# Separate q and k, paired 64-row scores and a new order of work in the second attention of a gated two-layer transformer block

### What is the reference?

```python
def _L1_xattn_ref(q, k, v, Wq, Wk, Wv, Wo, bo, mask):
    DIM = 128
    HEADS = 16
    DIM_HEAD = 64
    SCALE = DIM_HEAD ** (-0.5)
    ...
    qh = split_heads(q @ Wq)
    kh = split_heads(k @ Wk)
    vh = split_heads(v @ Wv)
    dots = jnp.einsum('bhid,bhjd->bhij', qh, kh) * SCALE
    mask_value = -jnp.finfo(dots.dtype).max
    dots = jnp.where(mask[:, None, None, :], mask_value, dots)
    causal = jnp.triu(jnp.ones((n, n), dtype=bool), k=1)
    dots = jnp.where(causal[None, None, :, :], mask_value, dots)
    attn = jax.nn.softmax(dots, axis=-1)
    out = jnp.einsum('bhij,bhjd->bhid', attn, vh)
    out = out.transpose(0, 2, 1, 3).reshape(b, n, h * d)
    return out @ Wo + bo
...
x = x + jnp.tanh(g_xattn[0]) * _L0_xattn_ref(_layernorm(x), ctx_1024, ctx_1024, ...)
x = x + jnp.tanh(g_ffn[0]) * _L0_ffn_ref(_layernorm(x), ...)
x = x + jnp.tanh(g_xattn[1]) * _L1_xattn_ref(_layernorm(x), ctx_1024, ctx_1024, ..., mask_BxS2_bf0)
x = x + jnp.tanh(g_ffn[1]) * _L1_ffn_ref(_layernorm(x), ...)
```

### What was edited?

A function of its own replaces the shared one for the second attention. Wq and Wk stay apart: a matmul makes two heads' q (or k) at once, 64 rows each, so a batch has 8 for q and 8 for k where it had 16 with the fused matrices. A head's scores contract over 64 rows; the even heads lie in rows 0 to 63 and the odd ones in rows 64 to 127, and the two of a pair follow each other into two banks. All 16 heads' scores run together into four banks, which afterwards take q, k and v of later batches. The value products of a batch run together too, once all its transposed probabilities are there, into two banks that also take the output and the transposed x. VectorE copies one of the four transposed groups. All 16 batches are written out. The experts phase before no longer multiplies Wq and Wk.

```diff
@@ new function, beside attention_phase
+def attention1_phase(nc, k, w):
...
+        ctxT = [t.sb(f"ctxT{i}", [128, S]) for i in range(4)]
+        xn = [t.sb(f"xn{i}", [128, D]) for i in range(2)]
+        xnT = [t.sb(f"xnT{i}", [128, S]) for i in range(2)]
+        qT = [t.sb(f"qT{i}", [128, HEADS // 2, S]) for i in range(2)]
+        kT = [t.sb(f"kT{i}", [128, HEADS // 2, S]) for i in range(2)]
+        v = [t.sb(f"v{i}", [128, INNER]) for i in range(2)]
+        bias = [t.sb(f"bias{i}", [128, S]) for i in range(2)]
+        probs = [t.sb(f"probs{i}", [128, G, S]) for i in range(2 * U)]
+        low = [t.sb(f"low{i}", [128, G]) for i in range(2 * U)]
+        total = [t.sb(f"total{i}", [128, G]) for i in range(2 * U)]
+        inv = [t.sb(f"inv{i}", [128, G]) for i in range(2 * U)]
+        pT = [t.sb(f"pT{i}", [128, G, S]) for i in range(U)]
+        oT = [t.sb(f"oT{i}", [128, INNER // 128, S]) for i in range(2)]
+
+        sc_ps = [t.ps(f"sc_ps{i}", [128, G, S]) for i in range(U)]
+        t_ps = [t.ps(f"t_ps{i}", [128, G, S]) for i in range(2)]
+        o_ps = [t.ps(f"o_ps{i}", [128, G, S]) for i in range(HALVES)]
+        y_ps, xt_ps = o_ps
...
+        @block.tensor
+        def _(pe):
+            def scores(b):
+
+                pe.wait_ge(q_ready, HALVES * (b + 1))
+                pe.wait_ge(k_ready, HALVES * (b + 1))
+                if b > EARLY:
+                    pe.wait_ge(v_ready, HALVES * (b - EARLY))
+                for half in range(HALVES):
+                    for hh in range(G):
+                        for odd in range(2):
+                            strip, c = slice(64 * odd, 64 * odd + 64), G * half + hh
+                            mm = nc.tensor.matmul(sc_ps[2 * half + odd][:, hh, :], qT[b % 2][strip, c, :], kT[b % 2][strip, c, :],
+                                                  start=True, stop=True)
+                    mm.then_inc(sc_made, 1)
+
+            def turn_probs(b, g):
+                pe.wait_ge(probs_ready, U * b + g + 1)
+                if g >= 2:
+                    pe.wait_ge(pT_ready, 3 * b + g - 1)
+                elif b and g == 0:
+                    pe.wait_ge(pT_ready, 3 * b)
+                elif b:
+                    pe.wait_ge(pT3_ready, b)
+                for hh in range(G):
+                    mm = nc.tensor.transpose(t_ps[g % 2][:, hh, :], probs[U * (b % 2) + g][:, hh, :], k.ident[:, :])
+                mm.then_inc(pT_made, 1)
+
+            def project_out(b):
+                pe.wait_ge(o_ready, HALVES * (b + 1))
+                for c in range(INNER // 128):
+                    mm = nc.tensor.matmul(y_ps[:, 0, :], oT[b % 2][:, c, :], k.wo1[:, c, :], start=(c == 0),
+                                          stop=(c == INNER // 128 - 1))
+                mm.then_inc(y_made, 1)
+
+            def turn_x(b):
+                pe.wait_ge(xn_ready, b + 1)
+                if b >= 4:
+                    pe.wait_ge(o_ready, HALVES * (b - 3))
+                elif b:
+                    pe.wait_ge(xnT_ready, b)
+                nc.tensor.transpose(xt_ps[:, 0, :], xn[b % 2][:, :], k.ident[:, :]).then_inc(xnT_made, 1)
+
+            def project_q(b):
+                pe.wait_ge(xnT_ready, b + 1)
+                for half in range(HALVES):
+                    if b:
+                        pe.wait_ge(masked, U * (b - 1) + half + 1)
+                    for hh in range(G):
+                        at = 128 * (G * half + hh)
+                        mm = nc.tensor.matmul(sc_ps[half][:, hh, :], k.wq1[:, at:at + 128], xnT[b % 2][:, :], start=True, stop=True)
+                    mm.then_inc(q_made, 1)
+
+            def project_k(b):
+                pe.wait_ge(ctx_in[b % 4], 16 * (b // 4 + 1))
+                for half in range(HALVES):
+                    if b:
+                        pe.wait_ge(masked, U * (b - 1) + half + 3)
+                    for hh in range(G):
+                        at = 128 * (G * half + hh)
+                        mm = nc.tensor.matmul(sc_ps[2 + half][:, hh, :], k.wk1[:, at:at + 128], ctxT[b % 4][:, :], start=True, stop=True)
+                    mm.then_inc(k_made, 1)
+
+            def project_v(b):
+                pe.wait_ge(ctx_in[b % 4], 16 * (b // 4 + 1))
+                for half in range(HALVES):
+                    if b + 1 < B:
+                        pe.wait_ge(q_ready, HALVES * (b + 1) + half + 1)
+                    else:
+                        pe.wait_ge(masked, U * b + half + 1)
+                    nc.tensor.matmul(sc_ps[half][:, :, :].rearrange("p a b -> p (a b)"), ctxT[b % 4][:, :],
+                                     k.wv1[:, 512 * half:512 * half + 512], start=True, stop=True).then_inc(v_made, 1)
+
+            def values(b):
+                pe.wait_ge(pT_ready, 3 * (b + 1))
+                pe.wait_ge(pT3_ready, b + 1)
+                pe.wait_ge(xnT_ready, min(b + 4, B))
+                if b:
+                    pe.wait_ge(x_ready, b)
+                if b >= EARLY:
+                    pe.wait_ge(v_ready, HALVES * (b - EARLY + 1))
+                for half in range(HALVES):
+                    for hh in range(G):
+                        for odd in range(2):
+                            h = 2 * (G * half + hh) + odd
+                            values_h = k.v1[:, b, DH * h:DH * h + DH] if b < EARLY else v[b % 2][:, DH * h:DH * h + DH]
+                            mm = nc.tensor.matmul(o_ps[half][64 * odd:64 * odd + 64, hh, :], values_h,
+                                                  pT[2 * half + odd][:, hh, :], start=True, stop=True)
+                    mm.then_inc(o_made, 1)
+
+            pe.wait_ge(k.att1_in, 16 * NW)
+            turn_x(0)
+            turn_x(1)
+            project_q(0)
+            project_k(0)
+            turn_x(2)
+            scores(0)
+            for b in range(B + 1):
+                if b == 0:
+                    project_q(1)
+                    project_k(1)
+                if b + 1 < B:
+                    scores(b + 1)
+                if b == 0:
+                    turn_x(3)
+                    project_q(2)
+                    project_k(2)
+                if b < B:
+                    turn_probs(b, 0)
+                    turn_probs(b, 1)
+                if b:
+                    project_out(b - 1)
+                    if b + 3 < B:
+                        turn_x(b + 3)
+                if b < B:
+                    turn_probs(b, 2)
+                    turn_probs(b, 3)
+                if b and b + 2 < B:
+                    project_q(b + 2)
+                    project_k(b + 2)
+                if EARLY <= b + 1 < B:
+                    project_v(b + 1)
+                if b < B:
+                    values(b)
+
+        @block.scalar
+        def _(act):
+            def take_xT(b):
+                act.wait_ge(xnT_made, b + 1)
+                if b >= 2:
+                    act.wait_ge(q_made, HALVES * (b - 1))
+                nc.scalar.activation(xnT[b % 2][:, :], xt_ps[:, 0, :], ACT.Copy).then_inc(xnT_ready, 1)
+
+            def take_q(b, half):
+                act.wait_ge(q_made, HALVES * b + half + 1)
+                if b >= 2:
+                    act.wait_ge(sc_made, HALVES * (b - 1))
+                nc.scalar.activation(qT[b % 2][:, G * half:G * half + G, :], sc_ps[half][:, :, :], ACT.Copy).then_inc(q_ready, 1)
+
+            def take_k(b, half):
+                act.wait_ge(k_made, HALVES * b + half + 1)
+                if b >= 2:
+                    act.wait_ge(sc_made, HALVES * (b - 1))
+                nc.scalar.activation(kT[b % 2][:, G * half:G * half + G, :], sc_ps[2 + half][:, :, :], ACT.Copy).then_inc(k_ready, 1)
+
+            def take_v(b, half):
+                act.wait_ge(v_made, HALVES * (b - EARLY) + half + 1)
+                if b >= EARLY + 2:
+                    act.wait_ge(o_made, HALVES * (b - 1))
+                nc.scalar.activation(v[b % 2][:, 512 * half:512 * half + 512], sc_ps[half][:, :, :].rearrange("p a b -> p (a b)"),
+                                     ACT.Copy).then_inc(v_ready, 1)
+
+            def exponentials(b, g):
+                act.wait_ge(low_ready, U * b + g + 1)
+                n = U * (b % 2) + g
+                for hh in range(G):
+                    last = nc.scalar.activation(probs[n][:, hh, :], probs[n][:, hh, :], ACT.Exp, bias=low[n][:, hh:hh + 1],
+                                                scale=-1.0, accum_out=total[n][:, hh:hh + 1])
+                last.then_inc(exp_done, 1)
+
+            def take_pT(b, g):
+                act.wait_ge(pT_made, U * b + g + 1)
+                if b:
+                    act.wait_ge(o_made, HALVES * b)
+                nc.scalar.activation(pT[g][:, :, :], t_ps[g % 2][:, :, :], ACT.Copy).then_inc(pT_ready, 1)
+
+            def take_qk(b):
+                for half in range(HALVES):
+                    take_q(b, half)
+                for half in range(HALVES):
+                    take_k(b, half)
+
+            take_xT(0)
```

(235 more changed lines are left out.)

### What did one profiled run look like?

How to read it: one execution, slowest core, us unless ns; L and a number is a source line. 1 busy time by engine, 2 the same in 40 slices (tenths; PEclk the granted TensorE clock), 3 DMA queues, 4 the chain that set the end, 5 groups by cost and what they waited for, 6 DMA issues and landing times. The chain is left out here.

```text
span 699.9 us, 15835 instructions
## 1 busy us (share of the span) xinstructions
PE 563.6 (81%) x4546; PEld 464.7 (66%) x4547; DVE 355.5 (51%) x939; ACT 383.9 (55%) x1494; POOL 292.3 (42%) x297
## 2 busy tenths in 40 slices
PE   2798988967991899950899999999999995502996
PEld 1355555546670799950888888888888884502995
DVE  3468888863620144424465555655655663430553
ACT  1678888833431343310676777777767773120663
POOL 3756666632476244444532222222222223053344
PEclk9999999985996899995889999999999999555999
DMA  3011221307011222223010101011010500013231
GB/s 90 4 54 54 76 79 53 125 2 193 20 50 53 52 70 71 72 68 95 5 50 6 51 5 51 21 35 49 4 49 4 177 1 8 1 68 113 62 97 46
DMA packets 32362, 38.17 MB, mean 55 GB/s; under 512 B 7104, under 2 KB 24896, under 8 KB 31776
## 3 DMA queue, kind: packets, MB, share of 16 engines
q1 hardware_dynamic: 28544, 29.33, 14.4%
q0 software_dynamic: 3776, 8.31, 3.3%
HBM read 29.32 MB, written 13.92 MB: 62 GB/s over the span
## 5 line engine op out<-in xcount | busy, mean ns | idle before, releaser
L614 POOL TENSOR_TENSOR att_probs<-att_probs,att_inv 128x512 f32<-128x512 f32 x128 | 133.0, 1040 | 218.4 <-DVE att_inv L694 218.4
L518 ACT ACTIVATE att_probs<-att_probs,att_low 128x128 f32<-128x128 f32 x256 | 98.9, 391 | 0.0
L518 ACT ACTIVATE att_probs<-att_sc_ps,att_low 128x128 f32<-128x128 f32 x256 | 90.0, 378 | 8.2 <-DVE att_low L668 8.1
L336 PE MATMUL att_t_ps<-kept_ident,att_probs 128*128 128x128 f32 x512 | 82.7, 286 | 12.4 <-DVE att_pT L689 12.4
L336 PEld LDWEIGHTS att_t_ps<-kept_ident,att_probs 128*128 128x128 f32 x512 | 60.0, 146 | 41.7 <-issue 26.2
L671 DVE SCALAR_TENSOR_TENSOR att_probs<-att_sc_ps,att_bias 128x512 f32<-128x512 f32 x64 | 44.2, 691 | 80.4 <-PE att_sc_ps L326 73.5
L1104 ACT ACTIVATE ffn_xt<-ffn_bank 128x128 f32<-128x128 f32 x62 | 17.2, 277 | 103.5 <-PE ffn_bank L1024 102.8
L1153 POOL DMA_INDIRECT slots<-ffn_rowbuf,ffn_slot x48 | 48.9, 1019 | 55.3 <-ACT ffn_rowbuf L1081 21.2
L1036 PE MATMUL ffn_bank<-ffn_xt,ffn_upw 128*128 128x128 f32 x496 | 69.9, 286 | 1.7 <-ACT ffn_xt L1104 1.5
L326 PE MATMUL att_sc_ps<-att_ctxT,att_qT 128*128 128x128 f32 x512 | 69.9, 280 | 0.5 <-DVE att_probs L671 0.5
L1046 PE MATMUL ffn_bank<-kept_wdn,ffn_hT 128*128 x496 | 67.3, 279 | 0.4 <-ACT ffn_hT L1117 0.2
(11 more groups left out here) (163 smaller groups left out, 1000.8 us busy)
## 6 DMA issues: line engine op xcount, KB each, us to landing
kept_wup<-in_up SPq DMA_DIRECT2D x16, 256.0 KB, 2.9
kept_wdn<-in_down SPq DMA_DIRECT2D x16, 256.0 KB, 3.2
ffn_xin<-slots SPq DMA_DIRECT2D x23, 128.5 KB, 2.2
ffn_xin<-slots SPq DMA_DIRECT2D x39, 65.0 KB
slots<-in_padding SPq DMA_DIRECT2D x8, 260.0 KB, 3.8
slots<-in_padding SPq DMA_DIRECT2D x8, 257.0 KB, 3.7
att_ctxT<-in_ctxT SPq DMA_DIRECT2D x32, 64.0 KB, 1.7
ffn_z<-outs SPq DMA_DIRECT2D x8, 256.0 KB, 4.6
```

Source lines behind the costliest of these rows:

```text
L336: mm = nc.tensor.transpose(t_ps[g % TB][:, hh, :], probs[U * q + g][:, hh, :], k.ident[:, :])
L518: last = nc.scalar.activation(p[:, hh, :], src[:, hh, :], ACT.Exp, bias=low[U * q + g][:, hh:hh + 1], scale=-1.0, accum_out=total[U * q + ...
L614: nc.gpsimd.tensor_tensor(p, p, wide(inv[U * q + g][:, :], S), ALU.mult).then_inc(probs_ready, 1)
```

### How fast was the old version?

| what | before |
|---|---|
| median time | 700.77 us |
| the profiled execution's own time | 701.72 us |
| its span | 699.9 us |
| mean granted TensorE clock | 0.908 of full |
| TensorE matmul busy | 563.6 us, 81% |
| ScalarE busy | 383.9 us, 55% |
| VectorE busy | 355.5 us, 51% |
| GpSimd busy | 292.3 us, 42% |

### Did it help?

Change in run time: -5.2%.

The kernel takes 663.37 us (median of 4, 662.1 to 665.6) against 700.55 us before, a ratio of 0.9478 with a 95% interval of 0.9454 to 0.9503. The profiled execution took 664.16 us, its span was 662.4 us.

A forecast was written before the change was run, and what follows sets the result against it. TensorE was taken to bound the second attention at 15.70 us a batch; saving 1.6 + 0.4 = 2.0 us gives 32 us over 16 batches, less 3 us for waits and 1 to 2 us in the start: 673 us, between 662 and 688.

The forecast's parts named there:

- TensorE bounds the stage before and after: Second attention: TensorE is busy 15.70 of 15.70 us a batch, so work it no longer does is saved.
- The scores halve: Second attention: 16 heads' scores, 3.6 us a batch, run as strip pairs in half, plus 0.2 us once; saves 1.6 us.
- The value products in one run: Second attention: one run of value products instead of four saves three times 0.14 us, 0.4 us a batch.
- Sixteen times a batch's saving: Second attention: 2.0 us saved in each batch gives 32 us over 16 batches.
- Waits through the shared banks, 0.2 us a batch: Second attention: banks shared by scores and projections, and value products awaiting all four transposes, cost 3 us in all.
- the way to 707 us: Second attention: ScalarE's fixed order closes a loop through shared banks, say 16.1 us a batch; slower given 0.07.
- 1 to 2 us lost in the start: Start of the second attention: the change costs 1 to 2 us there.
- The fused matrices cost nothing before: Before the second attention: the fused weights' matmuls lay before a wait for scattered rows, so dropping them brings nothing.

The follow-up runs named there:

- The order with three changes: Kernel after the change, but in each half the four even heads' scores come before the four odd ones: 678.3 us, ratio 0.9672 to the kernel before.

### Why was the prediction right, and which terms were too small?

**The main cause.** The kernel became 37 us faster (663.37 against 700.55 us) because TensorE, busy without a gap in the second attention, has 12.97 us of work in a batch instead of 15.69. The largest part, 1.68 of these 2.72 us, is the overlap of paired score matmuls in two 64-row strips. With everything of the change kept and only the score matmuls over all 128 rows (each then adds up the scores of two heads), their run takes 3.67 us instead of 1.99 and the kernel 688.69 us. With 64-row matmuls that all use the same strip (which leaves the odd heads out) it takes 3.77 us and the kernel 693.11 us. So about 25 of the 37 us hang on the two strips at work at once, not on the smaller matmul, the single run or the four banks. The other 12 us come with the new order of work.

**TensorE bounds the stage before and after: right.** It was busy 15.70 of 15.70 us in a batch before and is 12.97 of 12.97 after, at full granted clock both times.

**The scores halve: right.** From two neighbouring strips in the first attention, which took 1.06 us where one after the other they would have taken about 1.8, the forecast was half of 3.6 us and 0.2 us more once in a run, 2.0 us. 1.99 was measured, against 3.67 before; the gain of 1.68 us was put at 1.6. The Trainium skill, in "TensorE: Matmul & The Clock Gate", section "The mechanism", says in its list of what overlaps that weight loads overlap running matmuls only when their row groups differ; a sentence above the list names a background weight buffer as a second way. The traces do not bear out the "only" of the list, and the measurement decides: over all rows, where the row groups never differ, halves of 128 columns with a weight load each start 112 ns apart, so four take 447 ns, and halves of 512 columns with one load each start 430 ns apart. Three more loads cost 17 ns, so loads are nearly hidden without strips; what the pairs add is that the matmuls themselves run at once. The same section speaks, for weight loads, of a reordering window 64 deep. With the eight even heads before the eight odd ones the run took 3.43 us against 3.77 in one strip: whatever that window holds, the overlap here reached three halves, and the order had to alternate.

**The value products in one run: right.** 0.4 us a batch forecast, 0.45 measured.

**What was missed: the other runs.** The sum took the grouping to help the value products only. But four transposes had cost 0.53 us and eight now cost 0.93 or 0.88, and whatever stood right behind value products had started 0.1 us late, four times a batch: 0.31 us less for transposes, 0.16 for projections, 0.10 for the output. With these 0.57 us a batch saved 2.72 us where 2.0 were forecast. That grouping is itself the cause was tried from the other side, for scores and transposes: with the scores in two runs and the transposes between them a batch lost 0.34 us and the kernel took 669.22 us. For the value products, and for what stood behind them, it is read from the timelines and was not tried.

**Sixteen times a batch's saving: wrong, it was 14 times.** From the first output projection to the last the kernel saves 38.3 us, which is 14.1 times 2.72, and outside that stretch almost nothing. So the 10 us between 673 us and the measured time are a sum of terms with both signs: 0.72 us more a batch, 11.5 us in 16 batches; about 5 us for waits and for a slower start that did not come; less 5 us for two batches' saving that is missing, and about 1 us that the phases around lose. That the total came within the range, near its fast end of 662 us, is in part luck: with the full 16 batches' saving it would have been some 658 us.

**Waits through the shared banks, 0.2 us a batch: wrong, there are none.** TensorE has no idle time in the steady batches. ScalarE has 10.86 us of work in 12.97, VectorE 9.12; the loop through ScalarE's fixed order, feared as the way to 707 us, never closed.

**1 to 2 us lost in the start: wrong, 0.3 us gained.** From TensorE's first matmul of the phase to the first output projection it was 35.0 us before and 34.7 after. That is a balance of two larger terms: with the score matmuls over all rows and the rest of the change kept, this stretch took 39.0 us, so the new order costs it 4 us, and the paired scores give 4.3 back. The new order does stall TensorE there for 4.69 us, waiting for a mask. With the masks issued earlier that stall went away and 3.38 us came back behind it, waiting for ScalarE's exponentials and copies. The first value products did start 1.8 us earlier, but TensorE was then granted half its clock (0.50), its value products and scores took 2.7 us longer, and the kernel took 664.86 us, within its scatter of 663.37.

**The fused matrices cost nothing before: right.** Their 3.7 us on TensorE stood ahead of a wait for data scattered by GpSimd; without them that wait grew from 17.00 to 21.04 us and ended at 228.7 instead of 229.0 us.

### What carries over to other kernels?

When an engine has no idle time in a stage, list its pieces by start-to-start times and ask of each whether it uses the whole array: scores that contract over 64 rows cost as much as over 128 unless neighbours in program order lie in different strips, and then a pair costs hardly more than one. The order must alternate at each matmul; eight of one strip followed by eight of the other brought 0.34 us where alternation brought 1.78. Once that is done, gather matmuls of one kind into one run, and look for a stall's successor, and at the clock behind it, before removing it: here the longest wait of the run-up could go and nothing was gained. And count batches by the steps that are really steady: of 16 batches' saving 14 came.

### What did the runs show of the hardware that was not expected?

- A change of strip lets the next strip's work start about 0.34 us early, three halves of 0.11 us: runs with no, one and three changes took 3.77, 3.43 and 2.75 us, and at each change three couples of halves start 4 to 6 ns apart instead of 111 or 112. The order with three changes kept 0.92 us of the gain over all 128 rows, which looked like a cheaper small matmul until all heads were put in one strip.
- A run of one kind of matmul cost something at its borders here: 0.19 us for a second run of paired scores (1.09 + 1.09 against 1.99 us), 0.15 us for four and four transposes against eight.
- Over all rows a weight load beside each 128 columns costs next to nothing: halves of 128 columns start 112 ns apart, halves of 512 columns 430 ns.
- A weight load of 64 x 128 takes 188 ns (median) against 192 ns for 128 x 128, in the kernel after (minimum, median and maximum in ns, first and last start in us):

```profile
L863 PEld LDWEIGHTS att_sc_ps<-att_kT,att_qT x512: 182/188/188, 339.0 to 533.1; 64*128 64x128 f32 x171
...
L901 PEld LDWEIGHTS att_sc_ps<-att_xnT,kept_wq x256: 186/192/364, 333.2 to 525.7; 128*128 128x128 f32 x128
```

The Trainium skill says so too ("TensorE: Matmul & The Clock Gate", section "LDWEIGHTS (loading the stationary operand)": the columns count, not the rows).
